# A mixture-of-experts router that takes the chosen experts from the logits, with its exponential and weights computed later

## The chip, the cores and the metric

The kernel runs on one core of a Trainium2 chip. A core has five engines that follow their own instruction lists and meet at semaphores: TensorE (PE, matmuls), VectorE (DVE), ScalarE (ACT), GpSimd (POOL) and SyncE (SP, which mostly starts DMAs). The metric is the time of one execution on the device in microseconds (us); lower is better. The time given for a kernel is the median of several executions.

## The reference, cut to what matters

A vision-transformer block: 32 images of 36 patches with two class tokens (38 tokens each, 1216 in all, 256 channels), attention with 16 heads, then a mixture of 8 experts of which each token uses 2. Only the choice of the experts and their weights concerns this change:

```python
router_logits = einsum('bsd,de->bse', residual, W_router)
router_probs = softmax(router_logits, axis=-1)
top_k_probs, top_k_idx = top_k(router_probs, 2)
top_k_probs = top_k_probs / (sum(top_k_probs, -1, keepdims=True) + 1e-08)
expert_weights = einsum('bsk,bske->bse', top_k_probs, one_hot(top_k_idx, 8))
...
output = einsum('bse,ebsd->bsd', expert_weights, expert_out)   # over all experts
```

The softmax keeps the order of the logits, so the two largest probabilities sit at the same indices as the two largest logits.

## The kernel before, in words

The tokens are worked on in four groups of 8 images; a group is 3 blocks of 3, 3 and 2 images (114, 114 and 76 tokens, one token to a partition). The work is a list of steps, made by `turn_steps` and read by every engine: each engine walks the same list and does its own part of each step, so the list sets the order on all of them. FIRST prepares group 0. LOOP runs three times, and each pass does the attention of one group and the embedding of the next. LAST does the attention of group 3. A step time t of the list (0 to 18) holds, for one quarter of a block, the scores `("S", t)` with their row maxima on DVE (`rowmax`, `nmax`), their exponentials on ACT (`("exp", t)`, four to a step, L819), the transposes (`PT`), the products with the values (`AV`) and, spread between them, everything else. PE has five PSUM banks for results, used in turn, so a matmul group waits until what was in its bank five groups earlier has been read (`mm_free`); the embedding `("emb", 0)` at t = 8, for one, takes the bank of `("S", 7)`, which ACT frees with `("exp", 7)`.

Routing: for every block, `("route", i)` leaves the logits in `LG` (128 partitions x 3 blocks x 8 experts). When a group's three blocks are in, the router works on all of them, in six parts of `choose`, at t = 0, 1, 2, 3, 6 and 7 of the **next** pass: part 0 finds the maxima (`top`) and subtracts the largest (`sh`); ACT takes the exponential (`ex`); part 1 normalises (`sm`, `ri`, `pr`); part 2 finds the maxima and the indices of the probabilities (`tpr`, `tix`); part 3 turns the indices into one-hot rows and their sum `A`; parts 4 and 5 compute the weights. `rank` (t = 4) counts on PE how many tokens went to each expert ahead of each token, from `A`; `place` (t = 5) makes row numbers of that on DVE (`pos_i`); and POOL scatters the token rows into `Xs` in DRAM, six indirect DMAs to a group (L657), while its `sent` at t = 7 tells DVE that the rows have gone. On DVE nearly every step of `choose` waits for the one before it through a semaphore (`s_ro`).

After LAST, one more group is to be routed with nothing beside it. This stretch is called the tail here: parts 0 to 3 of `choose`, `rank`, `place`, a table `tab` of where each expert's blocks of 128 rows begin, and then parts 4 and 5. SP, PE, ACT, POOL and DVE each read that table into registers (`all_bounds`, L504 and L505). SP reads it before it loads the first block of rows, `xs`, from `Xs` (L606); that load also needs the scatters of the first choice. When it has landed, PE transposes it, POOL begins to load the weights of further experts (L492), and the experts' stage runs, block after block. At the end POOL gathers the results (L735), and DVE adds them up.

Of the kernel before, what the change touches and what calls it, by code (L numbers as in the profile page):

```python
# [10 lines left out]
ALU = mybir.AluOpType  # L11
# [13 lines left out]
GROUPS = 4  # L25
# [32 lines left out]
def vit_tower(nc, x, cls_tok, tok_W, tok_b, tok_class, tok_pos, w_q, w_k, w_v, w_u, b_u,  # L58
# [15 lines left out]
    with ctx:  # L74
# [667 lines left out]
        def _(act):  # L742
# [29 lines left out]
            def turn(T, g):  # L772
                for kind, i in T.steps:
# [32 lines left out]
                    if kind == "v":  # L806
                        mm_full(act, T, g, use)
                        act.activation(v_dst(i), v_src(T, i), ACT.Copy).then_inc(s_mmact, 1)  # L808
                    if kind == "choose" and i == 1:
                        act.wait_ge(s_sh, g + 1)  # L810
                        act.activation(flat(ex), flat(sh), ACT.Exp).then_inc(s_rexp, 1)
                    if kind == "exp":
# [352 lines left out]
        def _(dve):  # L1165
# [40 lines left out]
            def bc3(t, n=NSUB):  # L1206

                return t.rearrange("p (s a) -> p s a", a=1).broadcast_to([P, n, EXPERTS])
# [3 lines left out]
                return t.rearrange("p (a e) -> p a e", a=1).broadcast_to([P, n, EXPERTS])  # L1212


            CHOSEN = (0, 3, 6, 12, 18, 22, CHOOSE)

            def choose(turn, part):

# [3 lines left out]
                def step(ins, wait=True):  # L1222

                    done[0] += 1
                    ins.then_inc(s_ro, 1)
                    if wait:
                        wait_first(dve, s_ro, done[0])

                h = [hot[:, bass.ds(turn, 1), k].rearrange("p a s e -> p (a s) e") for k in range(2)]
                if part == 0:  # L1230
                    for s in range(NSUB):
                        step(dve.max(top[:, s, :], LG[:, s, :]), s == NSUB - 1)
                    dve.tensor_tensor(sh[:], LG[:], bc3(top[:, :, 0]), ALU.subtract).then_inc(s_sh, 1)
                if part == 1:
                    dve.wait_ge(s_rexp, turn + 1)
                    step(dve.tensor_reduce(sm[:], ex[:], AX.X, ALU.add))
                    step(dve.reciprocal(ri[:], sm[:]))
                    step(dve.tensor_tensor(pr[:], ex[:], bc3(ri[:]), ALU.mult))
                if part == 2:
                    for s in range(NSUB):  # L1240
                        step(dve.max(tpr[:, s, :], pr[:, s, :]), s == NSUB - 1)
                    for s in range(NSUB):
                        step(dve.max_index(tix[:, s, :], tpr[:, s, :], pr[:, s, :]), s == NSUB - 1)
                if part == 3:
                    step(dve.tensor_copy(tif[:], tix[:, :, 0:2]))
                    step(dve.tensor_tensor(lohi[:, 0, :], tif[:, :, 0], tif[:, :, 1], ALU.min), False)
                    step(dve.tensor_tensor(lohi[:, 1, :], tif[:, :, 0], tif[:, :, 1], ALU.max))
                    for k in range(2):
                        step(dve.tensor_tensor(h[k], be(iota[:]), bc3(lohi[:, k, :]), ALU.is_equal), k == 1)

                    step(dve.tensor_tensor(A[:], h[0], h[1], ALU.add))
                    dve.sem_inc(s_A, 1)
                if part == 4:
                    step(dve.tensor_tensor(sm[:], tpr[:, :, 0], tpr[:, :, 1], ALU.add))
                    step(dve.tensor_scalar(sm[:], sm[:], 1e-8, None, ALU.add))
                    step(dve.reciprocal(ri[:], sm[:]))
                    step(dve.tensor_tensor(pw[:], pr[:], bc3(ri[:]), ALU.mult))
# [163 lines left out]
            with dve.Fori(0, GROUPS - 1) as g:  # L1421
                turn(LOOP, g)
            turn(LAST, GROUPS - 1)
            for part in range(4):
                choose(GROUPS, part)
            dve.wait_ge(s_mm, END["mm"] + 1)
            place(GROUPS, bank[0][0:BM, 0:NSUB * EXPERTS].rearrange("p (s e) -> p s e", s=NSUB), final=True)
# [4 lines left out]
            def step(ins):  # L1432
                done[0] += 1
                ins.then_inc(s_tb, 1)
                dve.wait_ge(s_tb, done[0])
# [10 lines left out]
            step(dve.tensor_copy(tab[:, 1, :], st[:]))  # L1446
            step(dve.tensor_tensor(nb[:], nb[:], st[:], ALU.add))
            dve.tensor_copy(tab[:, 2, :], nb[:]).then_inc(s_tab, 1)
            choose(GROUPS, 4)
            choose(GROUPS, 5)  # L1450

            step(dve.scalar_tensor_tensor(out=sty[:], in0=st[:], scalar=float(P), in1=yshift[:],
                                          op0=ALU.mult, op1=ALU.add))
# [96 lines left out]
```

## Time and profile before

| | |
|---|---|
| time, median of 3 runs | 509.55 us (508.36 to 511.7) |
| the profiled execution: its time | 511.16 us |
| its span, first to last instruction | 509.2 us |
| mean granted clock of PE, as a share of the full one | 0.935 |
| PE busy | 422.7 us, 83% |
| DVE busy | 278.2 us, 55% |
| ACT busy | 206.8 us, 41% |
| POOL busy | 168.0 us, 33% |

The span is what the rows of the trace cover, and 1.96 us lie around it in the profiled execution. A granted clock of 1.00 is 2.4 GHz, and 0.50 is 1.2 GHz. Busy shares are means over stages with different limits, so they tell which engine does the most work, and not which one a given moment waits for.

### The profile page before, as it was taken

The page shows a single profiled execution, that of the slowest core. Times are in us where ns is not written, and L with a number is a line of the kernel's source. Part 1 is how long each engine was busy: PE and PEld are TensorE (multiplying, and loading weights), DVE is VectorE, ACT ScalarE, POOL GpSimd, SP SyncE. Part 2 cuts the span into 40 slices and gives each one's busy share as a digit, 9 for nine tenths or more (in the row PEclk, how much of TensorE's full clock was granted, in tenths as well). Part 3 has the DMA queues.
Part 4 walks back from the last instruction along what each step waited for, and adds up shares of the span by engine and source line. Part 5 has one row for each costly group of instructions (what it writes and reads, how often), then busy time and mean ns, then how long its engine had stood idle before and what let it go on. Part 6 is the DMA issues. An engine that isn't in the chain of part 4 may idle for free.

```text
span 509.2 us, 10099 instructions
## 1 busy us (share of the span) xinstructions
PE 422.7 (83%) x3032; PEld 370.7 (73%) x3032; DVE 278.2 (55%) x841; ACT 206.8 (41%) x534; POOL 168.0 (33%) x153
## 2 busy tenths in 40 slices
PE   2779999999999999999999988318999999899300
PEld 1768889988898988889988878316887877788200
DVE  3761565722766623747414674453667775676433
ACT  2365763336753436635245555201434442443100
POOL 4132051200042100222100547053157283552873
PEclk9989999999999999999999997757999999999855
DMA  7999970000210000012400120228254565332334
GB/s 187 360 368 368 348 252 9 3 3 1 70 49 1 0 2 0 18 32 92 156 1 1 47 86 2 77 67 277 76 183 129 174 200 178 93 94 65 89 93 122
DMA packets 40182, 55.63 MB, mean 109 GB/s; under 512 B 5989, under 2 KB 31238, under 8 KB 40003
## 3 DMA queue, kind: packets, MB, share of 16 engines
q1 hardware_dynamic: 26126, 32.70, 19.2%
q0 software_dynamic: 7824, 15.21, 10.0%
q10 hardware_dynamic: 6196, 7.34, 5.2%
q8 instruction: 12, 0.20, 0.1%
q14 instruction: 24, 0.19, 0.1%
HBM read 32.48 MB, written 22.71 MB: 108 GB/s over the span
## 4 chain that ended last, share of the span: by engine, by line
PE 61%; issue 13%; DMA 7%; POOL 6%; DVE 6%; ACT 3%; SPq 2%; ACTq 0%; POOLq 0%; DVEq 0%
PE bank L906 13%; PE bank L908 11%; PE bank L907 11%; PE bank L992 8%; PE bank L1016 5%; POOL raws L735 5%; PE bank L1003 3%; DMA xs<-Xs 3%; PE bank L1144 2%; PE bank L987 2%; DMA X<-in_x_dram 2%; DMA Ys<-ysb 1%; DVE hid L1490 1%; PE bank L1028 1%; PE bank L915 1%
## 5 line engine op out<-in xcount | busy, mean ns | idle before, releaser
L657 POOL DMA_INDIRECT Xs<-xn,pos_i x30 | 33.8, 1126 | 124.8 <-DVE pos_i L1280 117.2
L1366 DVE TENSOR_REDUCE rowmax<-bank 114x4 f32<-114x456 f32 (+1 forms) x48 | 27.6, 575 | 55.4 <-PE bank L992 53.4
L819 ACT ACTIVATE PP<-bank,nmax 114x114 f32<-114x114 f32 (+1 forms) x192 | 50.4, 355 | 7.8 <-DVE nmax L1370 7.6
L992 PE MATMUL bank<-KT,QT 64*114 64x114 f32 (+1 forms) x384 | 45.8, 259 | 0.0
L992 PEld LDWEIGHTS bank<-KT,QT 64*114 64x114 f32 (+1 forms) x384 | 37.8, 165 | 10.7 <-issue 10.7
L1016 PE MATMUL bank<-V,PP 114*114 114x65 f32 (+1 forms) x384 | 41.3, 251 | 0.1
L1016 PEld LDWEIGHTS bank<-V,PP 114*114 114x114 f32 (+1 forms) x384 | 38.8, 171 | 0.3 <-ACT PP L829 0.3
L674 POOL TENSOR_TENSOR Wgl<-raws,Wgh 128x1024 fp32r<-128x1024 f32 x8 | 19.1, 2390 | 57.9 <-ACT Wgh L857 53.4
L735 POOL DMA_INDIRECT raws<-Ys,posy_i x24 | 28.8, 1200 | 16.5 <-issue 16.5
L808 ACT ACTIVATE V<-bank 114x512 f32<-114x512 f32 (+1 forms) x24 | 14.3, 596 | 47.5 <-PE bank L908 47.5
L829 ACT ACTIVATE PP<-bank 114x456 f32<-114x456 f32 (+1 forms) x48 | 24.4, 509 | 19.9 <-PE bank L1003 19.8
L906 PE MATMUL bank<-Wuh,OTh 128*114 128x256 f32 (+1 forms) x96 | 29.1, 303 | 1.9 <-DVE OTl L1204 1.9
L906 PE MATMUL bank<-Woh,hTh 128*128 (+1 forms) x96 | 29.1, 303 | 1.5 <-DVE hTl L1494 1.5
L874 ACT ACTIVATE hTh<-bank 128x512 fp32r<-128x512 f32 x23 | 13.8, 598 | 38.9 <-PE bank L1144 38.9
L907 PE MATMUL bank<-Wul,OTh 128*114 128x256 f32 (+1 forms) x96 | 28.5, 297 | 0.0
L908 PE MATMUL bank<-Wuh,OTl 128*114 128x256 f32 (+1 forms) x96 | 28.5, 296 | 0.0
L870 ACT ACTIVATE gact<-gsum 128x512 f32<-128x512 f32 x23 | 14.4, 627 | 32.6 <-DVE gsum L1485 32.6
L684 POOL TENSOR_TENSOR rstd<-veps,minus_half 114x1 f32<-114x1 f32 (+1 forms) x12 | 7.8, 648 | 59.3 <-DVE veps L1302 59.3
L907 PE MATMUL bank<-Wol,hTh 128*128 (+1 forms) x96 | 27.1, 282 | 0.0
L908 PE MATMUL bank<-Woh,hTl 128*128 (+1 forms) x96 | 27.0, 282 | 0.0
L1003 PE MATMUL bank<-ident,PP 114*114 114x114 f32 (+1 forms) x192 | 25.3, 254 | 0.0
L804 ACT ACTIVATE QT<-bank 128x304 f32<-128x304 f32 x32 | 13.7, 431 | 26.9 <-PE bank L908 26.9
(200 smaller groups left out, 1261.3 us busy)
## 6 DMA issues: line engine op xcount, KB each, us to landing
Xs<-zero SPq DMA_DIRECT2D x1, 11264.0 KB, 37.0
Ys<-zero SPq DMA_DIRECT2D x1, 3584.0 KB
X<-in_x_dram SPq DMA_DIRECT2D x24, 144.0 KB
raws<-in_L_ffn_W_gate_dram POOLq DMA_DIRECT2D x6, 512.0 KB, 4.4
raws<-in_L_ffn_W_up_dram POOLq DMA_DIRECT2D x6, 512.0 KB, 5.5
raws<-in_L_ffn_W_out_dram POOLq DMA_DIRECT2D x6, 512.0 KB, 7.0
Ys<-ysb ACTq DMA_DIRECT2D x24, 128.0 KB, 1.7
xs<-Xs SPq DMA_DIRECT2D x23, 128.0 KB, 2.8
```

The source lines that it names most:

```text
L657: pool.indirect_dma_start(out=Xs, out_offset=bass.IndirectOffsetOnAxis(ap=pos_i[0:NS[s], k, s:s + 1], axis=0), in_=xn2[0:NS[s], s, :], in_ ...
L674: pool.tensor_tensor(lo, raw[k][:, j * 1024:(j + 1) * 1024], hi.bitcast(F32), ALU.subtract).then_inc(s_wlo, 1)
L735: pool.indirect_dma_start(out=gath[k][0:n, b, :], out_offset=None, in_=Ys, in_offset=bass.IndirectOffsetOnAxis(ap=posy_i[0:n, b // NSUB, k ...
L819: ins = act.activation(Pr[0:n, r, h * n:(h + 1) * n], T.bank_of(("S", i))[0:n, h * n:(h + 1) * n], ACT.Exp, bias=nmax[0:n, r, h:h + 1], sc ...
L829: act.activation(PT[0:n, r, 0:4 * n], T.bank_of(use)[0:n, 0:4 * n], ACT.Copy).then_inc(s_tpact, 1)
L906: pe.matmul(dst, a_hi, b_hi, start=first, stop=False)
L907: pe.matmul(dst, a_hi, b_lo, start=False, stop=False)
L908: return pe.matmul(dst, a_lo, b_hi, start=False, stop=last)
L992: ins = pe.matmul(dst[0:n, h * n:(h + 1) * n], QT[r, half * 4 + h, t], KT[r, half * 4 + h, t], start=False, stop=(h == 3))
L1003: ins = pe.transpose(T.bank_of(use)[0:n, h * n:(h + 1) * n], Pr[0:n, r, h * n:(h + 1) * n], ident[0:n, 0:n])
L1016: ins = pe.matmul(T.bank_of(use)[0:n, h * (HD + 1):(h + 1) * (HD + 1)], PT[0:n, r, h * n:(h + 1) * n], V[0:n, s, (half * 4 + h) * 2 + par, :],
L1366: dve.tensor_reduce(rowmax[0:n, r, :], T.bank_of(use)[0:n, 0:4 * n].rearrange("p (h k) -> p h k", h=4), AX.X, ALU.max).then_inc(s_rm, 1)
```

## The change

The experts are chosen from the logits themselves: part 1 takes the indices of `top` in `LG`, and part 2 makes the one-hot rows and `A`, one step time earlier than before. The subtraction `sh` comes behind `A`. ACT's exponential is done at t = 3 instead of t = 1. Part 3 is gone; part 4, at t = 6, first does the sum, the reciprocal, the product and the three maxima that stood in parts 1 and 2, and then what it did before. In the tail, parts 0 to 2 stand ahead of `place`, and all the rest of the arithmetic follows behind `tab`. `CHOSEN` holds the semaphore's count at which each part starts. The count of instructions on every engine stays as it was (651 rows on DVE, 397 on ACT).

```diff
@@ ACT, turn
-                    if kind == "choose" and i == 1:
+                    if kind == "choose" and i == 3:
                         act.wait_ge(s_sh, g + 1)
                         act.activation(flat(ex), flat(sh), ACT.Exp).then_inc(s_rexp, 1)
@@ DVE, choose
-            CHOSEN = (0, 3, 6, 12, 18, 22, CHOOSE)
+            CHOSEN = (0, 3, 6, 12, 12, 22, CHOOSE)
...
                 if part == 0:
                     for s in range(NSUB):
                         step(dve.max(top[:, s, :], LG[:, s, :]), s == NSUB - 1)
-                    dve.tensor_tensor(sh[:], LG[:], bc3(top[:, :, 0]), ALU.subtract).then_inc(s_sh, 1)
                 if part == 1:
-                    dve.wait_ge(s_rexp, turn + 1)
-                    step(dve.tensor_reduce(sm[:], ex[:], AX.X, ALU.add))
-                    step(dve.reciprocal(ri[:], sm[:]))
-                    step(dve.tensor_tensor(pr[:], ex[:], bc3(ri[:]), ALU.mult))
+                    for s in range(NSUB):
+                        step(dve.max_index(tix[:, s, :], top[:, s, :], LG[:, s, :]), s == NSUB - 1)
                 if part == 2:
-                    for s in range(NSUB):
-                        step(dve.max(tpr[:, s, :], pr[:, s, :]), s == NSUB - 1)
-                    for s in range(NSUB):
-                        step(dve.max_index(tix[:, s, :], tpr[:, s, :], pr[:, s, :]), s == NSUB - 1)
-                if part == 3:
                     step(dve.tensor_copy(tif[:], tix[:, :, 0:2]))
...
                     step(dve.tensor_tensor(A[:], h[0], h[1], ALU.add))
                     dve.sem_inc(s_A, 1)
+                    dve.tensor_tensor(sh[:], LG[:], bc3(top[:, :, 0]), ALU.subtract).then_inc(s_sh, 1)
                 if part == 4:
+                    dve.wait_ge(s_rexp, turn + 1)
+                    step(dve.tensor_reduce(sm[:], ex[:], AX.X, ALU.add))
+                    step(dve.reciprocal(ri[:], sm[:]))
+                    step(dve.tensor_tensor(pr[:], ex[:], bc3(ri[:]), ALU.mult))
+                    for s in range(NSUB):
+                        step(dve.max(tpr[:, s, :], pr[:, s, :]), s == NSUB - 1)
                     step(dve.tensor_tensor(sm[:], tpr[:, :, 0], tpr[:, :, 1], ALU.add))
...
@@ DVE, the tail
-            for part in range(4):
+            for part in range(3):
                 choose(GROUPS, part)
```

DVE in the tail, from the maxima of the logits to the first instruction of `place`. Before:

```order
L1232 MAX top<-LG 128x8 x2
L1233 TENSOR_TENSOR sh<-LG,top 128x24 [waits s_ro]
L1236 TENSOR_REDUCE sm<-ex 128x3 [waits s_rexp]
L1237 RECIPROCAL ri<-sm 128x3 [waits s_ro]
L1238 TENSOR_TENSOR pr<-ex,ri 128x24 [waits s_ro]
L1241 MAX tpr<-pr 128x8 [waits s_ro]
L1241 MAX tpr<-pr 128x8 x2
L1243 MAX_INDEX tix<-tpr,pr 128x8 [waits s_ro]
L1243 MAX_INDEX tix<-tpr,pr 128x8 x2
L1245 CAST tif<-tix 128x6 [waits s_ro]
```

And the same place now:

```order
L1232 MAX top<-LG 128x8 x2
L1235 MAX_INDEX tix<-top,LG 128x8 [waits s_ro]
L1235 MAX_INDEX tix<-top,LG 128x8 x2
L1237 CAST tif<-tix 128x6 [waits s_ro]
L1238 TENSOR_TENSOR lohi<-tif 128x3 [waits s_ro]
L1239 TENSOR_TENSOR lohi<-tif 128x3
L1241 TENSOR_TENSOR hot<-iota,lohi 128x24 [waits s_ro]
L1241 TENSOR_TENSOR hot<-iota,lohi 128x24
L1243 TENSOR_TENSOR A<-hot 128x24 [waits s_ro]
L1245 TENSOR_TENSOR sh<-LG,top 128x24 [waits s_ro]
L1272 TENSOR_TENSOR rk<-bank,region 114x24 [waits s_mm]
```

The seven instructions from `sh` to the last `MAX` of `pr`, with the wait for ACT (`s_rexp`) among them, have left the way to `tix`; `sh` stands between `A` and `rk`.

DVE in a pass of the loop at t = 6 and 7, from `O` of the values to the row maximum of `("S", 7)`. Before:

```order
L1386 TENSOR_TENSOR O<-bank,rsum 114x4x64 [waits s_rs]
L1254 TENSOR_TENSOR sm<-tpr 128x3
L483 REGISTER_ALU
L1255 TENSOR_SCALAR sm<-sm 128x3 [waits s_ro]
L483 REGISTER_ALU
L1256 RECIPROCAL ri<-sm 128x3 [waits s_ro]
L483 REGISTER_ALU
L1257 TENSOR_TENSOR pw<-pr,ri 128x24 [waits s_ro]
L483 REGISTER_ALU
L445 REGISTER_ALU [waits s_ro]
L1366 TENSOR_REDUCE rowmax<-bank 114x4 [waits s_exp,s_mm]
```

And now:

```order
L1385 TENSOR_TENSOR O<-bank,rsum 114x4x64 [waits s_rs]
L1248 TENSOR_REDUCE sm<-ex 128x3 [waits s_rexp]
L483 REGISTER_ALU
L1249 RECIPROCAL ri<-sm 128x3 [waits s_ro]
L483 REGISTER_ALU
L1250 TENSOR_TENSOR pr<-ex,ri 128x24 [waits s_ro]
L483 REGISTER_ALU
L1252 MAX tpr<-pr 128x8 [waits s_ro]
L1252 MAX tpr<-pr 128x8 x2
L483 REGISTER_ALU
L1253 TENSOR_TENSOR sm<-tpr 128x3 [waits s_ro]
```

Six instructions (the three of the old part 1 and three `MAX`) have come in ahead of `sm`, and so ahead of the row maximum of `("S", 7)`; the same six, with their order kept, stand in the tail between `tab` (L1447) and L1253.

## Rows read from the trace of the kernel before

**Rows 1.** The page's chain that ended last, shares of the span by engine.

```profile
PE 61%; issue 13%; DMA 7%; POOL 6%; DVE 6%; ACT 3%; SPq 2%; ACTq 0%; POOLq 0%; DVEq 0%
```

**Rows 2.** Busy us by stretch; the last three columns are clock, DMA, GB/s.

```profile
200.00:300.00 100.00, 98.19 (x793) 86.88 (x793) 54.47 (x211) 49.40 (x150) 21.52 (x23) 1.00 0.14 45
...
330.00:350.00 20.00, 6.88 (x21) 5.49 (x22) 8.05 (x39) 0.38 (x1) 11.22 (x12) 0.50 0.42 134
```

**Rows 3.** Timeline of DVE, tail: start, us, engine, line, operation [idle <-releaser].

```profile
327.70 0.18 DVE L1233 TENSOR_TENSOR sh<-LG,top 128x24 f32<-128x24 f32 x1
328.18 0.18 DVE L1236 TENSOR_REDUCE sm<-ex 128x3 f32<-128x24 f32 x1 [0.29 <-ACT ex L850]
...
329.16 0.09 DVE L1243 MATCH_VALUE_LOAD tix<-tpr,pr 128x8 f32 x1
...
330.48 0.18 DVE L1251 TENSOR_TENSOR A<-hot 128x24 fp32r<-128x24 f32 x1
...
334.67 0.17 DVE L1448 CAST tab<-nb 128x8 int32<-128x8 f32 x1
...
334.94 0.51 DVE L1255 TENSOR_SCALAR sm<-sm 128x3 f32<-128x3 f32 x1
...
339.34 0.48 DVE L1497 MEMSET hTl<- 128x512 f32 x1
345.00 0.42 DVE L1473 TENSOR_TENSOR bTl<-bank,bTh 128x256 fp32r<-128x256 f32 x1 [5.17 <-ACT bTh L866]
350.41 0.69 DVE L1485 TENSOR_TENSOR gsum<-bank,bgu 128x512 f32<-128x512 f32 x1 [4.99 <-issue]
```

**Rows 4.** Chain that ended last, 318 to 372 us: start, us, what.

```profile
330.82 0.34 PE bank L945
...
334.86 0.56 SPq L504
...
341.43 2.30 DMA xs<-Xs
```

**Rows 5.** Waits: who for whom, us in total, times, longest.

```profile
DVE sm L1236 <- ACT ex L811: 13.2, 4, 3.3
```

**Rows 6.** Timeline of DVE in the third pass of the loop.

```profile
198.73 0.18 DVE L1236 TENSOR_REDUCE sm<-ex 128x3 f32<-128x24 f32 x1 [3.29 <-ACT ex L811]
199.06 0.18 DVE L1237 RECIPROCAL ri<-sm 128x3 f32<-128x3 f32 x1 [0.15 <-DVE sm L1236]
...
201.07 0.30 DVE L1241 MAX8 tpr<-pr 128x8 f32<-128x8 f32 x3
201.51 0.09 DVE L1243 MATCH_VALUE_LOAD tix<-tpr,pr 128x8 f32 x1
```

**Rows 7.** Timeline of all engines, third pass, steps 7 and 8.

```profile
216.95 0.17 DVE L1255 TENSOR_SCALAR sm<-sm 128x3 f32<-128x3 f32 x1 [0.16 <-DVE sm L1254]
...
218.01 1.11 POOL L657 DMA_INDIRECT Xs<-xn,pos_i  x1 [0.31 <-issue]
...
218.74 0.35 DVE L1370 TENSOR_SCALAR nmax<-rowmax 114x4 f32<-114x4 f32 x1
...
219.69 1.09 ACT L819 ACTIVATE PP<-bank,nmax 114x114 f32<-114x114 f32 x4
...
221.77 0.36 PE L906 MATMUL bank<-Wth,pTh 128*114 128x256 f32 x1
```

**Rows 8.** Timeline of POOL and DVE, end of attention and tail.

```profile
315.67 2.37 POOL L674 TENSOR_TENSOR Wol<-raws,Woh 128x1024 fp32r<-128x1024 f32 x1
315.91 2.29 DVE L1409 TENSOR_SCALAR xn<-H,mv,rstd 114x256 f32<-114x256 f32 x1
...
334.37 1.11 POOL L657 DMA_INDIRECT Xs<-xn,pos_i  x1 [0.30 <-issue]
```

**Rows 9.** Busy time by stretch around PE's restarts.

```profile
308.00:312.00 4.00, 4.00 (x20) 3.85 (x20) 1.25 (x6) 2.38 (x4) 3.82 (x3) 0.50 0.02 6
...
351.00:352.00 1.00, 1.00 (x11) 1.00 (x10) 0.88 (x3) 0.86 (x2) 0.00 (x0) 1.00 0.90 324
```

More of the change, by code:

```diff
@@ L1448, in _ @@
             dve.tensor_copy(tab[:, 2, :], nb[:]).then_inc(s_tab, 1)
-            choose(GROUPS, 4)
-            choose(GROUPS, 5)
+            for part in (4, 5):
+                choose(GROUPS, part)
             step(dve.scalar_tensor_tensor(out=sty[:], in0=st[:], scalar=float(P), in1=yshift[:],
```

## The prediction

> **What bounds the kernel now.** I first read the chain of work that ended last: PE holds 61% of it, DVE 6%, ACT 3% [rows 1]. So an edit on DVE pays only where DVE stands in that chain. Then the table by stretch: in 100 us of the loop PE is busy for 98.19 us; from 330 to 350 us it is busy for 6.88 of 20 us, at the 1.2 GHz level (0.50) [rows 2]. The loop is therefore a place where DVE works beside PE and must only not be late, and the tail is where everything waits for the router. The chain shows this link by link: the first matmul of `rank` starts at 330.82, 0.16 us after `A` (330.48, 0.18 long); SP's first table load at 334.86, 0.02 us after `tab` (334.67, 0.17 long); the load of `xs` at 341.43, after the eight table loads [rows 3, 4]. Last I looked at the wait that the change touches most: DVE waits 13.2 us in total for ACT's `ex`, in four instances of up to 3.3 us [rows 5].
>
> **The tail, what is removed.** Before, DVE starts `sh` at 327.70 and the first `tix` at 329.16 [rows 3]. Now `tix` reads `top` and `LG`, which are complete where `sh` used to start, with the same wait ahead of it; its shape is the same. So everything from `tix` on comes 329.16 - 327.70 = **1.46 us** earlier: `sh`, the hop to ACT and back (`sm` starts at 328.18), and 0.98 us of sum, reciprocal, product and maxima (328.18 to 329.16). From there the links named above carry the 1.46 us on: `rank`, `place`, `tab`, SP's table loads, `xs`. In the chain `rank` to `xs` nothing is anchored to a fixed time: SP's table loads take 341.43 - 334.86 = 6.57 us up to the issue of `xs`, and they start at `tab`.
>
> **The tail, what is added.** `sh` stands between `A` and `rk`. It takes 0.18 us, and DVE was idle there while PE ran `rank`: `A` ends at 330.66, and `place` needs PE's result. The semaphore for `rank` is raised before `sh`. Cost nothing; without that cover 0.2 us. Behind `tab` DVE gets the 0.98 us of arithmetic. Before, its last work there ends at 339.34 + 0.48 = 339.82, and the next work that depends on `xs` starts at 345.00 [rows 3]. Now these are 339.82 - 1.46 + 0.98 = 339.34 and 345.00 - 1.46 = 343.54, so 4.2 us of cover remain. ACT's exponential and its table load also finish inside this wait. Cost nothing; were the cover gone, 0.98 us.
>
> **What is late next.** When `xs` comes earlier, PE's restart, POOL's weight loads (they wait for `xs`) and DVE's own table loads (4.99 us, up to `gsum` at 350.41 [rows 3]) all follow it, so the experts' stage should begin as it did, 1.46 us earlier. The scatters could be a bound: POOL starts one at 334.37 [rows 8], the second of six; `xs` needs the first three, which begin well ahead of the old 341.43, and all of them shift with `pos_i`. I count no loss.
>
> **The loop, what is removed.** The wait of 3.29 us for `ex` goes [rows 6]. I give it no gain: DVE waited there at t = 1, its next work needed PE's next scores, and PE was full [rows 2]. With the same reasoning LAST gets nothing from it. ACT's `ex` at t = 3 is one instruction among copies that PE takes only later; nothing.
>
> **The loop, what is added.** At t = 6 DVE does six more instructions ahead of `rowmax` and `nmax` of `("S", 7)`. A dependent pair has a pitch of 199.06 - 198.73 = 0.33 us, and three maxima with their wait 201.51 - 201.07 = 0.44 us [rows 6]. That makes 3 x 0.33 + 0.44 = 1.43 us. Who waits: ACT's `("exp", 7)`, and behind it PE's `("emb", 0)`, which takes the bank. `nmax` moves from 218.74 to 220.17 and, at the 0.35 us that it took there, ends at 220.52; `exp` moves from 219.69 to about 220.55 and ends at 221.64 instead of 220.78; PE began the embedding at 221.77 [rows 7]. The slack left is **0.13 us** in this pass, at the worst, and 0.3 us if `nmax` takes less. So I take zero for the three passes, and keep the upper end for the range. In LAST no embedding follows and the pitch is the shorter one of the tail (0.98 us for the six), so nothing is late there.
>
> **A rule on ports.** The row that speaks against the change is one on POOL: `nmax` at 218.74 ends at 219.09, just where the scatter of 218.01 ends (219.12) [rows 7]; the `TENSOR_SCALAR` of the tail takes 0.51 us from 334.94 and ends with the scatter of 334.37 + 1.11 [rows 3, 8]; and `xn` takes 2.29 us beside a POOL subtraction of 2.37 us [rows 8]. So a `TENSOR_SCALAR` on DVE can be held until POOL is done, though the one at 216.95 was not [rows 7]. The Trainium skill (SBUF — State Buffer, Who interferes with whom) says the same: a DVE operation in a two-port mode and a GpSimd instruction exclude each other for a whole instruction, with `tensor_scalar` among those that can enter such a mode, while one with a single input outside it is free. By that rule the six added instructions are harmless themselves, and the two `TENSOR_SCALAR`s that they push later (`sm` + 1e-8 and `nmax`) may be held. Its price here is the second rival below.
>
> **Sum.** The profiled execution took 511.16 us; less 1.46 us in the tail and plus 0 in the loop this is 509.70 us. It stood 1.61 us above the median of 509.55, and the saving is an absolute one, so the forecast is 509.55 - 1.46 = **508.1 us**.
>
> **Rivals.**
>
> 1. *The loop gives part of it back.* Two held instructions, each by the 0.34 us by which the tail's `TENSOR_SCALAR` exceeds the 0.17 of the same instruction at 216.95 [rows 7], come to 0.68 us; `nmax` at 218.74 already has 0.18 of it. Then `exp` ends 0.5 us later than above, at 222.14, 0.37 us late, and with three passes 1.1 us: 508.1 + 1.1 = 509.2. For it: the slack of 0.13 us. Against: holding needs the two engines to meet, and the pushed times can miss each other as well.
> 2. *Slower: the loop costs more than the tail gives.* Place: the same two instructions at t = 6. If each is held for a whole scatter, 1.11 us in place of 0.17, this is 0.94 us twice, less the 0.18 already there: 1.70 us, less the slack of 0.13, or 1.57 us a pass and 4.7 us in three. 509.55 - 1.46 + 4.7 = **512.8 us**. It makes the kernel slower from 0.13 + 1.46/3 = 0.62 us of further holding in each pass on. Against: no row shows a scatter holding DVE for more than 0.5 us.
> 3. *PE's clock falls otherwise.* PE ran at 0.50 from 308 to 312 us while fully busy, and rose back to 1.00 by 351 us, several us after its restart [rows 9]. Such a stretch of 4 us holds 2 us of work at the full clock. One more or one less of it is 2 us: 506.1 or 510.1. The spread of the three runs before, 3.3 us, has that size. The Trainium skill (TensorE: Matmul & The Clock Gate, What's actually happening) says that the monitor of activity runs freely and isn't reset by a kernel, which would make this luck between executions and no effect of the change. No row here shows its cause.
> 4. *The change doesn't shorten the tail*, because something else holds `xs` (a scatter, SP). 509.6. Against: each link starts within 0.2 us of the one before.
>
> **How the numbers follow.** Forecast 0.62; rival 1 0.14; rival 2 0.04; rival 3 down 0.08 and up 0.09; rival 4 0.03. The forecast's own range is 507.1 to 509.1, for the median of runs that spread over 3.3 us moves by about 1 us. For 8 times in 10 the range takes in rivals 1, 3 and 4 nearly whole and leaves out rival 2 and the far ends of rival 3: 505.9 to 510.3. About 1% (5.1 us) is what a measurement of this kernel can tell from no change. All cases but the ends of rivals 2 and 3 lie within it: within 1% 0.95, faster by more 0.02, slower by more 0.03.
>
> **What would show it.** In the profile of the changed kernel: `tix` starts 0.04 us after the last `top` in the tail; the time from the last `LG` copy to `A` falls by 1.46 us, and so does that from the copy to `xs`; DVE idles for over 4 us before its first `bTl`; the wait of DVE for `ex` (13.2 us) is gone; `("exp", 7)` starts 0.6 to 0.9 us later against the scores of its step and a pass of the loop keeps its length. It would be wrong if the three passes grow, if SP's load of `xs` waits for a scatter, or if the experts' stage, which I take as a block, has other waits for its DMAs.

## The result: 509.73 us, a ratio of 1.0035, where 508.1 us was forecast

The changed kernel took **509.73 us** (median of 20 runs, 508.26 to 512.2), the kernel before 508.57 us (20 runs beside it, 505.27 to 511.7). The ratio is **1.0035**, with a 95% interval of 1.0018 to 1.0052. The forecast was a gain of 1.46 us. Three later comparisons of the same two kernels gave 0.9985, 1.0003 and 0.9994 (e2, e8, e15 below). So the changed kernel is as fast as the one before, within some tenths of a per cent, and the gain of the tail is missing from the whole time.

The profiled execution took 508.69 us, with a span of 506.7 us and a mean granted clock of 0.935. That is 2.5 us less than the span before, which misleads: single executions of either kernel differ by 4 to 6 us. Of the 2.5 us, 1.9 lie behind DVE's first `gsum`, in the experts' stage, which took 158.7 us before and 156.9 now; over all 17 profiles of this document that stage, with the same work, took 155.6 to 160.0 us. The two traces have to be compared stage by stage.

The chain that ended last, by engine:

```profile
PE 58%; issue 14%; DVE 8%; POOL 6%; DMA 5%; ACT 3%; SPq 2%; DVEq 1%; ACTq 0%; POOLq 0%
```

DVE's share has gone from 6 to 8%, and DVE's own queue (DVEq) from 0 to 1% [rows 1]. The stretches that answer to [rows 2, 9]; the last three columns are clock, DMA share and GB/s:

```profile
200.00:300.00 100.00, 97.95 (x789) 86.47 (x789) 54.16 (x205) 48.80 (x150) 21.33 (x22) 1.00 0.14 45
330.00:350.00 20.00, 7.51 (x28) 6.12 (x29) 8.36 (x43) 1.89 (x3) 11.21 (x12) 0.54 0.48 159
308.00:312.00 4.00, 4.00 (x22) 3.85 (x22) 1.81 (x6) 3.19 (x8) 3.82 (x2) 0.50 0.02 6
...
351.00:352.00 1.00, 0.18 (x2) 0.00 (x0) 0.83 (x3) 0.46 (x2) 0.00 (x0) 1.00 1.02 397
```

In these two stretches the clock is where it was before. In 100 us of the loop PE is busy for 0.24 us less than before; that small number points to what went wrong.

**The tail did what was forecast.** DVE from the last logits to the experts' first sums, with start, duration and, in brackets, the idle time ahead:

```profile
327.99 0.16 DVE L1413 COPY LG<-bank 76x8 f32<-76x8 f32 x1 [1.27 <-PE bank L1096]
...
328.53 0.09 DVE L1235 MATCH_VALUE_LOAD tix<-top,LG 128x8 f32 x1
...
329.85 0.18 DVE L1243 TENSOR_TENSOR A<-hot 128x24 fp32r<-128x24 f32 x1
330.18 0.18 DVE L1245 TENSOR_TENSOR sh<-LG,top 128x24 f32<-128x24 f32 x1
...
334.04 0.17 DVE L1447 CAST tab<-nb 128x8 int32<-128x8 f32 x1
...
335.29 0.17 DVE L1254 TENSOR_SCALAR sm<-sm 128x3 f32<-128x3 f32 x1
...
339.32 0.48 DVE L1496 MEMSET hTl<- 128x512 f32 x1
344.36 0.42 DVE L1472 TENSOR_TENSOR bTl<-bank,bTh 128x256 fp32r<-128x256 f32 x1 [4.55 <-ACT bTh L866]
...
349.83 0.69 DVE L1484 TENSOR_TENSOR gsum<-bank,bgu 128x512 f32<-128x512 f32 x1 [5.05 <-issue]
```

The links of the chain behind it:

```profile
330.19 0.34 PE bank L945
...
334.24 0.56 SPq L504
...
340.88 2.21 DMA xs<-Xs
```

Before, the last copy into `LG` started at 327.17:

```profile
327.17 0.16 DVE L1414 COPY LG<-bank 76x8 f32<-76x8 f32 x1 [1.27 <-PE bank L1096]
```

From that copy to `A` it was 3.31 us [rows 3], and is 1.86: 1.45 less. To `tab` it was 7.50 and is 6.05; to SP's first table load 7.69 and 6.25; to `xs` 14.26 and 12.89 [rows 4]; to `bTl` 17.83 and 16.37; to `gsum` 23.24 and 21.84. So 1.4 to 1.5 us are carried through the whole tail. DVE idles for 4.55 us ahead of `bTl`, so the arithmetic behind `tab` is hidden.

**At t = 6 the forecast held to 0.1 us too,** once what was already lost at step 5 is taken off. All engines, third pass:

```profile
218.45 1.11 POOL L657 DMA_INDIRECT Xs<-xn,pos_i  x1 [0.30 <-issue]
...
219.09 0.44 DVE L1254 TENSOR_SCALAR sm<-sm 128x3 f32<-128x3 f32 x1
...
220.48 0.63 DVE L1365 TENSOR_REDUCE rowmax<-bank 114x4 f32<-114x456 f32 x1 [0.29 <-DVE pw L1256]
221.14 0.17 DVE L1369 TENSOR_SCALAR nmax<-rowmax 114x4 f32<-114x4 f32 x1
...
221.35 1.10 ACT L819 ACTIVATE PP<-bank,nmax 114x114 f32<-114x114 f32 x4 [0.83 <-DVE nmax L1369]
...
222.50 0.38 PE L906 MATMUL bank<-Wth,pTh 128*114 128x256 f32 x1
```

The exponential of step 7 ends at 222.45, and PE begins the embedding at 222.50. The first scores of this pass began at 189.16 (188.76 before), so the embedding starts 33.34 us into the pass; before it was 33.01 [rows 7]. But 0.31 of these 0.33 us were there already at step 5, 8 us earlier. The exponential ends 33.29 us into the pass, where 32.88 was worked out (221.64 - 188.76): 0.41 us later, and 0.10 without the 0.31. DVE's wait for `ex` (13.2 us before [rows 5]) is gone.

**The loss stands in `place`,** which the change doesn't touch. DVE and PE in pass 2 of the kernel before:

```profile
137.20 0.18 DVE L1273 TENSOR_TENSOR rk<-bank,region 114x24 f32<-114x24 f32 x1
...
138.09 0.17 DVE L1280 CAST pos_i<-posf 114x3 uint32 x1 [0.17 <-DVE posf L1278]
...
138.84 0.17 DVE L1280 CAST pos_i<-posf 114x3 uint32 x1 [0.18 <-DVE posf L1278]
138.92 0.76 DVE L1284 SCALAR_TENSOR_TENSOR carry<-A,live,carry 114x8 fp32r<-114x8 f32 x3
...
140.24 0.31 DVE L1332 TENSOR_TENSOR pTl<-bank,pTh 128x144 fp32r<-128x144 f32 x1 [0.31 <-DVE live L1288]
...
140.91 0.49 PE L915 MATMUL bank<-ident,Xr 112*128 112x112 f32 x3
```

And now:

```profile
137.27 0.18 DVE L1272 TENSOR_TENSOR rk<-bank,region 114x24 f32<-114x24 f32 x1
...
138.23 0.17 DVE L1279 CAST pos_i<-posf 114x3 uint32 x1 [0.24 <-DVE posf L1277]
...
139.24 0.17 DVE L1279 CAST pos_i<-posf 114x3 uint32 x1 [0.44 <-DVE posf L1277]
139.31 0.77 DVE L1283 SCALAR_TENSOR_TENSOR carry<-A,live,carry 114x8 fp32r<-114x8 f32 x3
...
140.64 0.31 DVE L1331 TENSOR_TENSOR pTl<-bank,pTh 128x144 fp32r<-128x144 f32 x1 [0.31 <-DVE live L1287]
...
141.31 0.48 PE L915 MATMUL bank<-ident,Xr 112*128 112x112 f32 x3 [0.27 <-DVE pTl L1333]
```

From `rk` to `carry` it was 1.72 us and is 2.04. The first `pos_i` waits 0.07 us longer, the second 0.26 us. PE's transposes of step 5 (`ident,Xr`) now wait 0.27 us for the `pTl` that stands behind `place` on DVE, and nothing in the pass gives that back: a pass is 73.30 to 73.37 us against 72.97 to 73.05. In three passes that is **1.0 us**. Of the second `pos_i` the chain shows what is in the wait:

```profile
138.62 0.18 DVE posf L1277
138.80 0.21 issue
139.01 0.04 DVEq L1270
...
139.24 0.10 DVE pos_i L1279
```

For 0.21 us DVE's queue waited for nothing that the profile shows.

### The profile page after: what moved, and what is told of

The parts are those of the page before. It is cut to its first block, busy times and chain, and to the rows that moved or that the text cites. A ratio compares the mean times of both kernels' runs of the same rounds, so it can differ in the third digit from the quotient of the medians.

```text
span 506.7 us, 10100 instructions
## 1 busy us (share of the span) xinstructions
PE 422.3 (83%) x3032; PEld 370.2 (73%) x3032; DVE 278.7 (55%) x841; ACT 207.3 (41%) x534; POOL 168.3 (33%) x153
## 4 chain that ended last, share of the span: by engine, by line
PE 58%; issue 14%; DVE 8%; POOL 6%; DMA 5%; ACT 3%; SPq 2%; DVEq 1%; ACTq 0%; POOLq 0%
PE bank L906 13%; PE bank L908 11%; PE bank L907 11%; PE bank L992 8%; POOL raws L735 5%; PE bank L1016 5%; PE bank L1003 3%; PE bank L1144 2%; DMA X<-in_x_dram 2%; PE bank L987 2%; DMA xs<-Xs 2%; DVE hid L1489 2%; DMA Ys<-ysb 1%; PE bank L915 1%; PE bank L1028 1%
## 5 line engine op out<-in xcount | busy, mean ns | idle before, releaser
L870 ACT ACTIVATE gact<-gsum 128x512 f32<-128x512 f32 x23 | 14.4, 627 | 32.7 <-DVE gsum L1484 32.7
```

## The experiments

All share one form: "pass" is the time from PE's first scores of one pass to those of the next, in passes 1 to 3 of the profile. The ratio is to the kernel before on the same chip, 12 runs against 23 to 35, with its 95% interval. "Second fall" says whether PE's clock, after its first fall in LAST, rose and fell again at 320 to 322 us, 6.8 us ahead of its last, long fall; it comes up at the end.

| kernel | tail | pass, us | median, us | ratio | second fall |
|---|---|---|---|---|---|
| before (profile) | old | 73.0 | | | yes |
| changed (first) | new | 73.30 to 73.37 | 509.73 | 1.0035 (1.0018 to 1.0052) | yes |
| e1 before again | old | 73.0 | 509.05 | 0.9986 (0.9961 to 1.0011) | no |
| e2 changed again | new | 73.30 to 73.33 | 509.27 | 0.9985 (0.9960 to 1.0009) | yes |
| e3 tail only | new | 73.0 | 507.94 | 0.9965 (0.9938 to 0.9993) | no |
| e4 loop only | old | 73.34 to 73.36 | 511.72 | 1.0046 (1.0020 to 1.0072) | yes |
| e5 weights at t = 3 | new | 72.95 to 73.07 | 507.73 | 0.9973 (0.9947 to 0.9999) | no |
| e6 value ahead | new | 73.24 to 73.27 | 507.71 | 0.9969 (0.9940 to 0.9997) | no |
| e7 before, value in `place` | old | 73.18 to 73.25 | 508.69 | 0.9996 (0.9975 to 1.0017) | no |
| e8 changed, third | new | 73.34 to 73.39 | 509.27 | 1.0003 (0.9981 to 1.0026) | yes |
| e9 six fillers | new | 73.70 to 73.78 | 510.09, one run | | yes, and stayed low |
| e10 seventeen fillers | new | 72.99 to 73.08 | 506.12 | 0.9936 (0.9916 to 0.9957) | no |
| e11 the same, value ahead | new | 72.94 to 73.02 | 508.73 | 0.9986 (0.9963 to 1.0009) | no |
| e12 before, shifted | old | 73.28, then 73.0 | 510.81, one run | | no |
| e13 as e10 | new | 72.99 to 73.14 | 507.64 | 0.9958 (0.9937 to 0.9980) | no |
| e14 as e11 | new | 72.95 to 73.02 | 506.83 | 0.9964 (0.9937 to 0.9991) | no |
| e15 changed, fourth | new | 73.33 to 73.41 | 508.86 | 0.9994 (0.9971 to 1.0017) | yes |

### Which half costs, and which gives

Both kernels were run again, and each half of the change alone, by two versions of `choose`:

```diff
 tail only                              loop only
-choose(g, i)            # all          +choose_new(g, i)        # exp at i == 3
+choose_old(g, i)        # loop          choose_old(GROUPS, part)
+choose_new(GROUPS, part)  # tail
```

> The kernel before, unchanged, as a control. Every theory expects a ratio of 1.000 within 0.002 to the kernel before. Its profile is a second draw: the loop to DVE's first copy of logits after the last pass should keep its times within 0.1 us, while the experts' stage should show how much it moves by itself (the two profiles of before and after differ there by about 2 us, in favour of after).

> The changed kernel, unchanged. Measured before at 1.0035 (+1.8 us); its one profile is 2.5 us shorter than that of before. Theory experts' stage: a second profile shows the stage from the load of xs to the last product longer than in the first profile by 2 us or more, since that one was a lucky draw. Theory loop: the second profile shows more than the 0.8 us that the loop has lost in the first one. Expected ratio 1.002 to 1.005 by both.

> Only the tail is changed (the experts chosen from the logits, exponential and weights behind the table); the four uses in the loop and in the last pass are as before. Theory loop (the loop costs all that is lost): the tail gives its 1.45 us, ratio 0.997, about 507.1 us against 508.6. Theory experts' stage (an earlier start of that stage costs more than it gives): ratio 1.002 or more, although every instruction up to the load of xs is 1.45 us earlier.

> Only the loop and the last pass are changed, the tail is as before. Theory loop: the loop costs what is lost plus what the tail gave, +3.2 us, ratio 1.006, and the profile shows each pass about 1 us longer. Theory experts' stage: the loop costs the 0.8 us of the profile, ratio 1.0015, and place waits longer at step 5 in passes 2 and 3 (0.33 us each) for register instructions.

The tail alone is faster (0.9965), the loop alone slower (1.0046), and both intervals leave out 1. The traces agree to some hundredths: from the last `LG` copy to `A` it is 1.86 us in e2 and e3, 3.31 in e1 and e4; a pass is 73.0 in e1 and e3, 73.3 in e2 and e4. So the tail gives, and the loop takes. The theory that an earlier start of the experts' stage costs more than it gives falls with e3. The size of the loop's loss fits neither expectation of e4 (73.35 us a pass, not 74; 1.0046, between 1.0015 and 1.006), and e2, at 0.9985, lies outside the 1.002 to 1.005 that both theories gave it: the 1.0035 of the first comparison did not come again.

### Is it the place of the six instructions?

```diff
 part 0, not in the last turn
+sh = LG - top            (ACT's ex at t = 1 again)
 part 3, at t = 3
+wait for ex; sm, ri, pr; three maxima of pr
 part 4, at t = 6
-wait for ex; sm, ri, pr; three maxima of pr
```

> Experts from the logits as in the change, but in the passes sh and ACT's exponential stay where they were before (t = 0 and 1), and the sum, reciprocal, product and three maxima stand at t = 3, in the slot that the one-hot rows left; in the tail as in the change. Theory register and slot (the passes lose 0.31 us in place because the value turn + 1 is now computed there, and 0.02 us at the embedding): the passes take 73.0 us again and the whole is as e3, ratio 0.9965. Rival (the passes lose because A and the indices come earlier, or because ACT's exponential moved among the copies of t = 3): A is early here too, so the passes would keep 73.3 us if that were the cause.

With the choice from the logits and the new tail, but the six instructions ahead of `place` (t = 3) and not behind it (t = 6), a pass is exactly that of the kernel before. The change in the loop can be had at no cost; what costs is on which side of `place` the six stand. As t = 6 itself lost only 0.02 us, `place` must feel it.

### The register instruction

A wait for a value that depends on the loop's counter needs the value in a register. The kernel before made `turn + 1` for its wait for `ex` (t = 1), and `place` used it again for `s_sent`. Now the wait for `ex` comes after `place`, and the list of instructions shows one more ahead of the first `pos_i`:

```
L1277 TENSOR_REDUCE posf<-tmp 114x3
L1270 REGISTER_ALU
L483 REGISTER_ALU [waits s_tb]
L1279 COPY pos_i<-posf 114x3 [waits s_sent]
```

The count of rows is the same as before (651); only the place differs. Two kernels tested it: the changed one with an always fulfilled wait that makes the value early, and the kernel before with one more value in `place`.

```diff
 e6: changed kernel, part 2                e7: kernel before, place
 dve.sem_inc(s_A, 1)                       wait_first(dve, s_sent, turn + 1)
+dve.wait_ge(s_A, turn + 1)               +if k == 0 and not isinstance(turn, int):    # loop only
                                          +    wait_first(dve, s_ro, turn * CHOOSE + 1)
```

> The changed kernel with one wait more on DVE, on s_A at turn + 1 right behind A; it is always fulfilled and only makes the value turn + 1 at t = 2 instead of in place. Register theory: in place the register instruction ahead of the first pos_i is gone, x5 comes at 25.19 us into a pass instead of 25.50, a pass loses at most 0.05 us, and the whole is 0.9 us or more faster than the changed kernel, near 0.9965 to 0.9975 of before. Rival (six instructions at t = 6 hold exp 7 and the embedding, as the prediction's first rival said): nothing changes, passes of 73.33 us.

> The kernel before with one register value more made in place ahead of the first pos_i (a wait for a count of s_ro that has long been reached), so that place has the form of the changed kernel, and nothing else moves. Register theory: passes of 73.3 us, x5 at 25.50 us, +1.0 us over three passes. If the loss grows on its way (a later last stage meeting a fall of TensorE's clock), the whole loses 1.5 to 2.5 us, ratio 1.003 to 1.005, as e4 did (1.0046); if not, ratio 1.002. Rival: passes of 73.0 us and ratio 1.000.

In e6 the first `pos_i` has its old wait, the second has not:

```profile
139.65 0.17 DVE L1280 CAST pos_i<-posf 114x3 uint32 x1 [0.18 <-DVE posf L1278]
...
140.66 0.17 DVE L1280 CAST pos_i<-posf 114x3 uint32 x1 [0.43 <-DVE posf L1278]
```

A pass is still 73.24 to 73.27 us. In e7 the one value more, with the wait that it is made for, lengthens a pass by 0.2 us (0.3 was expected), so such an instruction does count there, but in the changed kernel it is the small part: 0.07 of 0.33 us. The theory that it was all of it has fallen. (The time of e6, 0.9969, would have confirmed it. The trace of the pass refutes it, and the trace decides, since the medians of twelve runs wander by more than the 0.9 us in question; see e13 and e14.)

### The supply of instructions

What is left is the 0.21 us of "issue" ahead of the second `pos_i`, in an instruction list that reads as before from `rk` on. What differs is how many instructions stand ahead: `rk` in the loop is row 144 of DVE's list, and was row 155 (the six instructions and the register instructions between them; the list leaves out semaphore instructions). The trace has a DMA queue for instructions. In the kernel as changed, 139.4 to 139.8 us:

```profile
DMA packets 1, 0.01 MB, mean 20 GB/s; under 512 B 0, under 2 KB 0, under 8 KB 0
...
q14 instruction: 1, 0.01, 5.3%
```

The page has 23 such packets with 0.19 MB, about 8 KB each. One comes at 139.69, 0.89 us after the piece of 0.21 began, and at 23.9 us of passes 2 and 3 in each of its four traces (in pass 1 only at 27.3 to 28.0 us); in the kernel before it comes 1.75 us earlier in the pass, at 137.87. It comes after the stop, so it is a sign of how far the list has been read, and not what DVE waits for in it. So the theory: DVE's instructions come in blocks, DVE stands still for 0.2 us where it crosses into the next, and removing eleven instructions from the part of the loop ahead of `place` has moved such a point from the row maximum ahead of `rk`, a wait that hides it, into the chain of dependent instructions in `place`. Small memsets of an unused tile, at t = 1, move it back:

```diff
 part 1, in the loop only (6 or 17)
+for j in range(N):
+    dve.memset(spare[:, j:j + 1], 0.0)
 e12: kernel before, once, ahead of the first step
+for j in range(120):
+    dve.memset(spare[:, j:j + 1], 0.0)
```

> The changed kernel with six small memsets of an unused tile on DVE at the end of part 1 (t = 1, where DVE has 3 us of idle time), in the three passes only. In the changed kernel a pass is 73.35 us against 73.0 before, and the loss stands in place: the first pos_i 0.06 us late, the second 0.25 us, of which 0.21 is a piece of the chain in which DVE waits for nothing that the trace shows. A packet of the instruction queue q14 follows that piece by 0.7 us (139.5 us in pass 2); in the kernel before it is 1.7 us earlier in the pass. Theory 'instruction supply': DVE's instructions come in blocks of some 128, and the end of a block now lies between the second posf and the second pos_i, since eleven rows moved from ahead of place to behind it. Six more instructions ahead of place move that point six rows up, to just ahead of the first pos_i: the first pos_i then waits some 0.25 us more, the second only 0.18, the pass stays at 73.3 to 73.35, and the packet of q14 comes about 0.8 us earlier in the pass. Rival 'this instruction': the second pos_i waits for something of its own (POOL's first scatter, a semaphore): it keeps its 0.44 us wherever the stream stands.

> As with six, but seventeen memsets ahead of place. Theory 'instruction supply': the end of the block moves up to the row maximum ahead of rk, which runs for 0.63 us and hides it, as in the kernel before; both places in pos_i lose the 0.21 us piece, the ident,Xr transposes come at 25.25 to 25.30 us of the pass (25.50 in the changed kernel, 25.20 before), a pass is 73.05 to 73.15 us, and the packet of q14 lies at 22.0 us of the pass, as before. The register instruction ahead of the first pos_i, 0.06 us, stays. Rival 'this instruction': 73.35 still. Rival 'what is ahead of it': the seventeen memsets delay something at t = 1 and the pass grows above 73.35. The total by the first theory: 0.7 us less than the changed kernel, 0.998 to 0.999 of the kernel before.

> Both repairs at once: the always fulfilled wait behind A, which makes the register value of s_sent ahead of place, and the seventeen memsets. Theory: the loss of 0.33 us a pass is the sum of the register instruction (0.06 to 0.1) and of the end of the block (0.21 to 0.25). Then the transposes come at 25.20, a pass is 73.0 to 73.05 us, as in the kernel before, although the six instructions at t = 6 stand ahead of nmax of step 7; and the total is that of the tail alone, 0.9965 to 0.998 of the kernel before. If a third part of the loss stands at t = 6 (rival 1 of the prediction), the pass stays above 73.1 us.

> The kernel before, loop and tail untouched, with 120 small memsets on DVE once, ahead of the first step (in a wait for x of 3.3 us; they may cost 1 to 3 us there, so that its total says nothing). Theory 'instruction supply': if the blocks lie at fixed places of the stream, 120 rows more are eight rows fewer by 128, the end of the block falls into place of the kernel before, eight rows later than it did, and the pass of the unchanged loop grows from 73.0 to 73.2 to 73.3 us, with a piece of 0.2 us at posf or the first pos_i. If the blocks are counted from the loop's first instruction (the branch), nothing changes: 73.0, with the packet of q14 at 22.0 us of the pass. Rival 'this instruction': 73.0 too, with the second pos_i at 0.18.

With six, the stop moved up to the first `pos_i`, and was larger (0.42 us). Pieces of the chain in pass 2 of e9:

```profile
138.34 0.19 DVE posf L1281
...
138.60 0.42 issue
...
139.13 0.10 DVE pos_i L1283
```

The packet came 0.2 us earlier in the pass, not 0.8 as expected, and the pass grew to 73.7, which was not expected: in pass 2, 0.1 us more in `place`, and 0.2 us at the end of the pass, from 68.1 us on. The queue has a packet there that the changed kernel lacks, so another such stop is likely, but that was not tested. With seventeen it is gone, and the packet comes at 20.7 us of the pass (22.0 was expected), during DVE's wait ahead of the row maximum. In e11, with both repairs, `place` reads as before:

```profile
137.65 0.17 DVE L1284 CAST pos_i<-posf 114x3 uint32 x1 [0.18 <-DVE posf L1282]
...
138.40 0.17 DVE L1284 CAST pos_i<-posf 114x3 uint32 x1 [0.18 <-DVE posf L1282]
138.48 0.76 DVE L1288 SCALAR_TENSOR_TENSOR carry<-A,live,carry 114x8 fp32r<-114x8 f32 x3
```

A pass of e11 is 72.94 to 73.02 us, that of the kernel before, with seventeen instructions more ahead of `place` and the six still at t = 6. In e10 it keeps the 0.05 us of the register instruction (transposes at 25.23 to 25.25 us of the pass; 25.20 in e11). The loss of 0.33 us a pass is thus shown to be the sum of two: 0.26 that goes by where the instructions lie in the list, here called the supply, and 0.07 for the register.

e12 adds the fillers to the kernel before, far ahead of the loop. In pass 1 of the unchanged loop, the stop falls into `place`, and that pass is 73.28 us:

```profile
67.60 0.17 DVE L1283 CAST pos_i<-posf 114x3 uint32 x1 [0.43 <-DVE posf L1281]
...
68.37 0.17 DVE L1283 CAST pos_i<-posf 114x3 uint32 x1 [0.18 <-DVE posf L1281]
```

Passes 2 and 3 are 73.04 and 72.98 us, with no stop in `place`. The queue shows why. Over those two passes, in e12 (118.30 to 264.30 us) and then in the kernel before (115.71 to 261.70 us):

```profile
q14 instruction: 1, 0.01, 0.0%
q14 instruction: 9, 0.07, 0.2%
```

In e12 the later passes run almost without packets, and the stop is gone with them; pass 1 of the same loop has packets (five) and the stop. That speaks for the supply. It also means that e12 can't tell from where the blocks are counted, which was its question: the first pass goes by the distance from the start of the program, and the later ones had next to nothing to fetch. Why this place of the loop spares the fetches stays open. Code far ahead of a loop can cost in its first pass alone, here 0.3 us.

The Trainium skill (Advanced Engine Details and Errata, ISA Cache) has an engine's instructions in a cache of two lines, of 16 KB or 256 instructions each. The trace agrees that they come in blocks, though those of DVE's queue are of 8 KB here. The loop's list on DVE, 296 rows without semaphore instructions, is shorter than two such lines, yet DVE's queue had four or five packets in passes 2 and 3 of every kernel but e12; so the size of the cache alone does not settle when a loop is fetched again.

### Which size does the loop have in the time?

> The changed kernel again, on the chip of the three above, to compare with them. Ratio 1.000 to 1.003; passes of 73.33 us; last stage of attention (from the first sum of the last pass to its last logits) 28.9 us as in both profiles so far, where the profiles of before and of e3 had 27.3 to 28.8 us.

> The kernel of the seventeen fillers once more, unchanged. It measured 0.9936 of the kernel before, its sister with the value ahead as well 0.9986, though the trace has the same pass (73.05 and 73.0 us) and the same tail in both. If the 2.5 us between them belong to the kernel, they come again: 0.992 to 0.9955 here. If they are the luck of a set of twelve runs (where in the stage PE's clock falls), both come out at 0.995 to 0.9985.

> The sister kernel once more, unchanged: 0.9975 to 1.0 if the difference belongs to the kernel, 0.995 to 0.9985 if it was luck. The tail alone should give 1.46 us, a ratio of 0.9971.

> The changed kernel once more beside them. By the trace it lies 1.0 us above the two kernels with fillers and 0.45 us below the kernel before: 0.998 to 1.0. If the clock makes its loop dearer than the trace shows, it lies above 1.0, as in the first comparison (1.0035).

The difference between e10 and e11 did not come again: 0.9936 and 0.9986 were 0.9958 and 0.9964 the second time. (From the trace e10 had been expected at 0.998 to 0.999, so its time lay below that both times, while its pass came out as forecast.) So a set of twelve runs is uncertain by 1 to 1.5 us, as the intervals say, and at times by more: the intervals of the first and second comparison of the changed kernel (1.0035 and 0.9985) do not touch. Only the pooled numbers bear weight. The four comparisons of the changed kernel have a mean ratio of 1.0004. The six of kernels with the same tail and a pass of 73.0 us (e3, e5, e10, e11, e13, e14) have 0.9964, a gain of 1.8 us, with an uncertainty of some 0.9 us by their scatter. The loop's share is the difference, 0.004 or about **2 us**. By the scatter of these ten ratios that is anything from 0.4 to 3.7 us. So it may be twice the 1.0 us that the three passes show, but the 1.0 us is not excluded.

The trace offers a place for a second part, without proving it. LAST is the same work in all of them (29.62 to 29.65 us from its first scores to the ninth of its twelve, in each of the 17 profiles). But PE's clock falls in LAST's end. Stretches from 320 to 326 us of the changed kernel:

```profile
320.00:326.00 6.00, 3.33 (x18) 2.89 (x16) 1.72 (x6) 0.43 (x1) 0.27 (x1) 0.72 0.00 0
```

and of e14, whose LAST begins within 0.5 us of the same time:

```profile
320.00:326.00 6.00, 2.55 (x22) 2.23 (x21) 2.13 (x7) 0.55 (x2) 0.55 (x1) 1.00 0.00 0
```

PE's clock was at 1.2 GHz from 321.11 to 324.52 in the first, with PE at work on both sides of the fall, and at 2.4 GHz throughout in the second; fewer matmuls kept PE busy for 0.8 us longer there. What the fall costs can be read from LAST as a whole, from its first scores to its last logits. The scores in both, and the logits of e14:

```profile
262.53 1.05 PE L992 MATMUL bank<-KT,QT 64*114 64x114 f32 x8
263.03 1.05 PE L993 MATMUL bank<-KT,QT 64*114 64x114 f32 x8
327.00 0.16 DVE L1418 COPY LG<-bank 76x8 f32<-76x8 f32 x1 [1.27 <-PE bank L1097]
```

With the logits of the changed kernel at 327.99, that is 65.46 us against 63.97. In all seven profiles with a second fall it is 65.4 to 65.8 us, in the ten without 63.2 to 64.3. So a second fall costs about 1.5 us. The changed loop had it in all five of its profiles (the first, e2, e4, e8, e15), and e9 with its longer pass had it too; the kernels with a pass of 73.0 and the new tail had it in none of six. The kernel before had it in one of two, and e6 and e7, with passes of 73.2 us, did not. In the profiles, then, the changed kernel lost 1.0 us in the loop and 1.5 us in LAST against those six. Against this as the rule for all executions stands the mean clock over all runs of a set, which was not clearly lower for the changed kernel (0.9344, 0.9365, 0.9363 and 0.9374, against 0.9348 to 0.9384 in the six). Whether a later LAST brings the fall, or luck did in the profiled executions, stays open.

## Why the prediction was wrong, by its own steps

- **The bound.** Right: DVE pays only where it stands in the chain. But the text took "DVE must only not be late" as true of t = 6 alone. DVE was in the chain at `place` as well.
- **The tail, removed: 1.46 us.** Right: 1.45 us to `A`, 1.37 to `xs` and 1.46 to `bTl`. In every profile with the new tail `xs` comes 12.8 to 13.0 us behind the last logits, in every one with the old tail 14.2 to 14.4. In the time it is 1.8 us (six comparisons, uncertain by some 0.9).
- **The tail, added: nothing.** Right: 4.55 us of idle time remain ahead of `bTl`, where 4.2 was worked out.
- **The loop, removed: no gain.** Right: e3 has the wait of 3.3 us for `ex` in its loop, e5 has none, and the pass is the same.
- **The loop, added: "So I take zero for the three passes".** This is the step that failed. Measured: 0.33 us a pass, 1.0 us in three by the trace; by the time 2 us, with 0.4 to 3.7 possible. What was worked out for t = 6 was right; the embedding starts 0.02 us late beyond what step 5 had lost. The error was to count the moved instructions only where they arrive. Where they left, the register value for `s_sent` had to be made inside `place`, and the supply of DVE's instructions stopped there for 0.2 us.
- **Rival 1, the loop gives 1.1 us of it back, 509.2 us.** Right in sign, and its 1.1 us lies close to the 1.0 measured, but that is luck, for place and cause were wrong: it laid the loss on two held instructions at t = 6. One was held there, `sm` + 1e-8, which took 0.44 us and ended with the scatter of 218.45, and it cost nothing: in pass 2, PE's lag behind the kernel before is 0.32 us from step 5 to the end of the pass, and doesn't grow at t = 6. The Trainium skill's rule on ports (SBUF — State Buffer, Who interferes with whom) agrees with that row, but decided nothing.
- **Rival 2** did not come: the `sm` + 1e-8 of the loop never took more than 0.45 us. **Rival 3**, a clock that falls otherwise, did come in the profiled executions, as a second fall worth 1.5 us; whether the change brought it is open, see above. **Rival 4** is refuted by the tail.
- **From the trace to the time.** The forecast was set on a median of three runs, 509.55; the larger sets have 508.57 to 509.46 for the same kernel. That alone is up to 1 us. By the trace the change should gain 1.46 - 1.0 = 0.5 us, a ratio of 0.999; the four comparisons have a mean of 1.0004, and the 1.0035 of the first was in part luck.

A version that keeps the gain exists: e5 (0.9973), which leaves the six instructions at t = 3, and the kernels with fillers (0.9961 in the mean of four). In the mean these are faster than both kernels, by 1.4 to 2 us.

## What to carry to other kernels

Where instructions are moved in a loop on an engine that other engines wait for, look at both ends, and at every chain of short dependent instructions in between: what the moved ones prepared for it (a register value), and where the instruction stream now has its breaks. An unexplained "issue" piece of 0.2 us inside such a chain, in the same instruction in every pass, that moves when idle instructions are put ahead, is most likely the supply, and the instruction queue is the place to look; put the break where the engine waits anyway. For differences under 2 us of 509, trust the pitch of the passes in the trace (it repeats to 0.1 us), and not one comparison of times.

## What the runs showed of the hardware

- DVE's instructions arrive in packets of 8 KB on a queue of their own, whose times in the pass move with fillers in DVE's list. Passes 2 and 3 of the kernel before take nine; those of e12, with the same loop behind 120 fillers, take one. A stop costs 0.21 us (0.42 in e9) inside a chain of dependent instructions, and nothing measurable in a wait (e11). What DVE waits for in it no row shows.
- One register instruction between two dependent DVE instructions cost 0.07 us in the changed kernel and, with a second wait, 0.18 us in e7.
- A mean clock of 0.001 more went with 0.4 us less in 35 runs of the kernel before (a correlation of -0.78, in two such sets), so the clock goes with over half of the spread of 5 to 6 us between executions. A second fall to 1.2 GHz in LAST went with about 1.5 us more from LAST's first scores to its last logits (17 profiles).
